# Attention keys taken from normalised rows with folded biases, states stacked in half the columns, and a convolution with two taps of one image per product

### What does this kernel compute?

```python
xn = x * scale + shift                                   # batch norm, per channel
y = conv3x3_depthwise(xn, conv_w, padding='SAME') + conv_b
h = y @ lin_w.T + lin_b                                  # per pixel, 64 -> 64
h = concatenate([cls_tok, h], axis=1)                    # 1 + 4096 tokens per image

hn = layernorm(h)                                        # (h - mean) / sqrt(var + eps), no gain, no bias
q, k, v = split(hn @ Wqkv + bqkv)
M = where(i >= j, 0.99 ** (i - j), 0)
h = h + ((q @ k.T) / sqrt(64) * M) @ v

hn = layernorm(h)
logits = hn @ Wr + br
gates = softmax(top2(logits))
h = h + sum_over_top2(gate * (relu(hn @ W1[e] + b1[e]) @ W2[e] + b2[e]))
```

### What was edited?

- Keys: scores need q·k and the state needs k⊗v. With k = hn Wk + bk, the score q·k is (q Wk^T)·hn + q·bk. The product Wq Wk^T is folded ahead of the groups, and one is added to each element of hn (`onef`), while the weights are adjusted by an offset so that the biases come out of the products with those raised rows. So the rows hn + 1 stand in place of the keys: `hnT` in the scores, and `ktok`, a ScalarE copy of `hn`, in the state. The k product, the v product with its turn, and the turn of k are gone; v is computed token-major by four products.
- States: the state is 128x64 (one image's block above the other's). The products for it write halves of the output partitions; the attention output is in two banks, one per image.
- Convolution: each image b of a pair has its own 128-partition tile, its channels once as they are and once shifted up by one image row (a copy by DMA). One product of a 128x64 weight does two taps (rows dy and dy+1) of one image; six passes per image cover nine taps. The early taps on ScalarE and VectorE are gone.
- The input x is loaded into `work` and `b2s`; the second pair's padded images lie in the experts' tile `wall`, so the experts' weights are loaded after the last convolution, and `b2s` after the second pair was shifted. The second pair is normalised over four steps of the pipeline.

```diff
-        state = sb("state", [P, 2 * STEPS, P])
-        state0 = sb("state0", [P, P])
+        state = sb("state", [P, 2 * STEPS, C])
+        state0 = sb("state0", [P, C])
...
+        def pass_view(g, n, b):
+
+            y0 = g % GPP * ROWS_G + n // 3
+            return image(g // GPP, b)[:, y0:y0 + ROWS_G, n % 3:n % 3 + IMG]
+
+        def last_part(g):
+
+            return min(PARTS - 1, (g % GPP * ROWS_G + ROWS_G) * PARTS // IMG)
...
                 for n in range(PARTS):
-                    y = slice(n * IMG // PARTS, (n + 1) * IMG // PARTS)
-                    sp.dma_start(xs[:, q, y, :], x[q].rearrange("p (y x) -> p y x", x=IMG)[:, y, :]
+                    y = part_rows(n)
+                    sp.dma_start(raw[q][:, y, :], x[q].rearrange("p (y x) -> p y x", x=IMG)[:, y, :]
                                  ).then_inc(x_in[q][n], 16)
-
-            sp.wait_ge(zeroed, 6)
+            sp.wait_ge(zeroed, 9)
+
+            def shift(q):
+                for n in range(PARTS):
+                    sp.wait_ge(img_ok, 2 * (q * PARTS + n + 1))
+                    y0, y1 = n * IMG // PARTS, (n + 1) * IMG // PARTS + (n == PARTS - 1)
+                    for b in range(2):
+                        sp.dma_start(image(q, b)[halves_of[1 - b], y0:y1, :],
+                                     image(q, b)[halves_of[b], y0 + 1:y1 + 1, :]).then_inc(shifted[q][n], 16)
+            shift(0)
             sp.dma_start(slots[EMPTY:SLOTS], empty[:, 0:ROW0]).then_inc(filled, 16)
+            shift(1)
             sp.dma_start(b2s[:], b2_row.to_broadcast([P, E * C])).then_inc(weights_in, 16)
-
-            sp.wait_ge(img_ok, PAIRS * PARTS)
-            sp.dma_start(wall[:], experts).then_inc(weights_in, 16)
             sp.dma_start(slots1.rearrange("(n p) c -> p n c", p=P),
                          empty[:].unsqueeze(1).to_broadcast([P, SLOTS1 // P, ROW1])).then_inc(filled1, 16)
+            sp.wait_ge(s_conv, 2 * GROUPS)
+            sp.dma_start(wall[:], experts).then_inc(weights_in, 16)
...
             def taps(g):
                 if later(g):
                     pe.wait_ge(s_hT, g)
-                for tap in range(EARLY, TAPS):
-                    pe.matmul(ps_conv[:, :], wtap[:, tap - EARLY, :], tap_view(g, tap), start=tap == EARLY,
-                              stop=False, skip_group_check=True)
-                pe.wait_ge(s_early, EARLY * (g + 1))
-                m = pe.matmul(ps_conv[:, :], linT[:], early[:], start=False, stop=True, skip_group_check=True)
-                m.then_inc(s_conv, 1)
+                q, n = g // GPP, last_part(g)
+                pe.wait_ge(img_ok, 2 * (q * PARTS + n + 1))
+                pe.wait_ge(shifted[q][n], 32)
+                for j in range(PASSES):
+                    for b in range(2):
+                        m = pe.matmul(ps_conv[b * C:(b + 1) * C, :], wtap[:, j, b, :], pass_view(g, j, b), start=j == 0,
+                                      stop=j == PASSES - 1, skip_group_check=True)
+                        if j == PASSES - 1:
+                            m.then_inc(s_conv, 1)
...
-            def kv(g):
+            def values(g):
                 pe.wait_ge(s_hnT, g + 1)
 
                 if later(g):
-                    pe.wait_ge(s_am, 2 * g)
                     pe.wait_ge(s_vtok, g)
-                for n, bank, done in ((1, ps_k, s_kmm), (2, ps_v, s_vmm)):
-                    pe.matmul(bank[:, :], wq[:, n, :], hnT[:], start=True, stop=True).then_inc(done, 1)
+                    pe.wait_ge(s_h2, g)
+                for s in range(STEPS):
+                    m = pe.matmul(ps_v[:, s * P:(s + 1) * P], hnT[:, s * P:(s + 1) * P], wq[:, 2, :],
+                                  start=True, stop=True)
+                m.then_inc(s_vmm, 1)
...
-            def turn_kv(g):
-                pe.wait_ge(s_v, g + 1)
-                for s in range(STEPS):
-                    m = pe.transpose(ps_v[:, s * P:(s + 1) * P], vT[:, s * P:(s + 1) * P], ident)
-                m.then_inc(s_vturn, 1)
-                pe.wait_ge(s_k, g + 1)
-                pe.wait_ge(s_h, min_groups(g, 2))
-                for s in range(STEPS):
-                    m = pe.transpose(ps_tok[:, s * P:(s + 1) * P], kT[:, s * P:(s + 1) * P], ident)
-                m.then_inc(s_kturn, 1)
-
...
                 for s in range(STEPS):
-                    m = pe.matmul(ps_p[:, s * P:(s + 1) * P], ktok[:, s * P:(s + 1) * P],
-                                  vtok[:, s * P:(s + 1) * P], start=True, stop=True)
-                m.then_inc(s_pmm, 1)
+                    for b in range(2):
+                        cols = slice(s * P + b * C, s * P + (b + 1) * C)
+                        m = pe.matmul(ps_p[b * C:(b + 1) * C, s * C:(s + 1) * C], ktok[:, cols], vtok[:, cols],
+                                      start=True, stop=True)
+                        if s == STEPS - 1:
+                            m.then_inc(s_pmm, 1)
...
+                pe.wait_ge(s_state, STEPS * g + STEPS - 1)
                 for s in range(STEPS):
                     c0 = s * P
-                    m = pe.matmul(ps_o[:, c0:c0 + P], qT[:, c0:c0 + P], state_at(g, s), start=False,
-                                  stop=s == STEPS - 1, skip_group_check=True)
-                m.then_inc(s_omm, 1)
+                    for b, bank in ((0, ps_o), (1, ps_v)):
+                        d = slice(b * C, (b + 1) * C)
+                        m = pe.matmul(bank[:, s * C:(s + 1) * C], qT[d, c0:c0 + P], state_at(g, s)[d, :],
+                                      start=False, stop=s == STEPS - 1, skip_group_check=True)
+                        if s == STEPS - 1:
+                            m.then_inc(s_omm, 1)
...
-            pipeline((0, taps), (1, kv), (0, turn_h), (1, q), (1, turn_kv),
+            pipeline((0, taps), (1, values), (0, turn_h), (1, q),
                      (1, scores), (3, ranks), (2, turn_hn2), (1, products),
                      (2, router), (1, attend), (0, turn_hn))
...
                     for s in range(lo, hi):
-                        v.wait_ge(s_state, 2 * STEPS * g + 2 * s)
-                        for b in range(2):
-                            d = slice(b * C, (b + 1) * C)
-                            v.scalar_tensor_tensor(state_at(g, s + 1, last=True)[d, d], state_at(g, s)[d, d], DECAY,
-                                                   ps_p[d, s * P + b * C:s * P + (b + 1) * C], ALU.mult, ALU.add
-                                                   ).then_inc(s_state, 1)
+                        v.wait_ge(s_state, STEPS * g + s)
+                        v.scalar_tensor_tensor(state_at(g, s + 1, last=True), state_at(g, s), DECAY,
+                                               ps_p[:, s * C:(s + 1) * C], ALU.mult, ALU.add).then_inc(s_state, 1)
...
             def residual(g):
-                v.wait_ge(s_omm, g + 1)
-                part = h2[:, home(g)]
-                v.scalar_tensor_tensor(part, ps_o[:, :].rearrange("p (t c) -> p t c", c=C),
-                                       kc[:, K_QDEC:K_QDEC + 1], part, ALU.mult, ALU.add).then_inc(s_h2, 1)
+                v.wait_ge(s_omm, 2 * (g + 1))
+                for b, bank in ((0, ps_o), (1, ps_v)):
+                    part = h2[:, home(g), b::2, :]
+                    m = v.scalar_tensor_tensor(part, bank[:, 0:STEPS * C].rearrange("p (s c) -> p s c", c=C),
+                                               kc[:, K_QDEC:K_QDEC + 1], part, ALU.mult, ALU.add)
+                m.then_inc(s_h2, 1)
...
                      (0, sums1), (0, center1),
-                     (1, masked(0)), (3, ranked), (1, masked(1)), (3, counted), (-1, early_taps(1, 2)),
+                     (1, masked(0)), (3, ranked), (1, masked(1)), (3, counted),
                      (1, states(0, 2)), (2, logits), (0, roots1),
                      (1, states(2, STEPS)), (0, scaled1), (3, picked), (1, residual), (3, slots_summed),
-                     (-1, early_taps(2, EARLY)), (3, slots_out))
+                     (3, slots_out))
...
+            def normalise(q, n):
+                act.wait_ge(x_in[q][n], 16)
+                for b in range(2):
+                    d = halves_of[b]
+                    act.activation(image(q, b)[d, 1:1 + IMG, 1:1 + IMG][:, part_rows(n), :], raw[q][d, part_rows(n), :],
+                                   ACT.Identity, bias=bn_s[d, 7:8], scale=bn_s[d, 5:6]).then_inc(img_ok, 1)
+            for n in range(PARTS):
+                normalise(0, n)
...
+            def keys(g):
+                act.wait_ge(s_ln1, LN * (g + 1))
+                if later(g):
+                    act.wait_ge(s_pmm, 2 * g)
+                act.activation(ktok.rearrange("p (t c) -> p t c", c=C), hn, ACT.Identity, bias=onef[:]
+                               ).then_inc(s_ktok, 1)
...
-            pipeline((2, square2), (0, h_bias), (1, kv_back), (0, h_back), (1, q_back), (-1, first_tap),
```

(94 more changed lines are left out.)

111 lines of the change are left out of this document (49 added, 62 removed).

### What does the profiler show before the change?

How to read it: one execution, slowest core, us unless ns; L and a number is a source line. 1 busy time by engine, 2 the same in 40 slices (tenths; PEclk the granted TensorE clock), 3 DMA queues, 4 the chain that set the end, 5 groups by cost and what they waited for, 6 DMA issues and landing times.

```text
span 851.3 us, 17962 instructions
## 1 busy us (share of the span) xinstructions
PE 721.6 (85%) x4714; PEld 489.6 (58%) x4714; DVE 622.3 (73%) x2363; ACT 449.9 (53%) x1558; POOL 465.6 (55%) x462
## 2 busy tenths in 40 slices
PE   1799999999999975489988887778879999999940
PEld 1356766667766655235765555555447777777620
DVE  4348999999999987814777678888537778777720
ACT  3456655666655552006987757676126555555510
POOL 0000444555444455640777777666617777777775
PEclk9899999999999997598999989999889999999975
DMA  7199990000000000122333323331032232233200
GB/s 264 75 341 174 189 143 15 18 19 18 19 15 15 16 18 18 32 58 47 83 81 84 79 69 76 70 72 35 8 104 63 75 77 74 73 77 84 77 20 0
DMA packets 88878, 61.24 MB, mean 72 GB/s; under 512 B 39369, under 2 KB 81268, under 8 KB 88548
## 3 DMA queue, kind: packets, MB, share of 16 engines
q1 hardware_dynamic: 71506, 41.96, 23.0%
q0 software_dynamic: 14656, 17.92, 7.1%
q10 hardware_dynamic: 2642, 0.52, 0.3%
HBM read 30.33 MB, written 33.24 MB: 75 GB/s over the span
## 4 chain that ended last, share of the span: by engine, by line
PE 51%; DVE 22%; issue 8%; POOL 7%; DVEq 6%; ACTq 2%; DMA 2%; ACT 1%; SPq 1%; POOLq 0%
PE ps_conv L607 10%; PE ps_turn L747 8%; POOL out L573 6%; DVE img L1318 4%; PE ps_q L784 3%; PE ps_k L784 3%; DVE img L1325 3%; DVEq L1310 3%; PE ps_o L694 2%; PE ps_q L669 2%; DVE img L1271 2%; DVE img L1274 2%; PE ps_p L681 2%; PE ps_conv L610 2%; DVE img L1268 2%
## 5 line engine op out<-in xcount | busy, mean ns | idle before, releaser
L548 POOL DMA_INDIRECT slot_rows<-rows,posi x128 | 143.7, 1122 | 199.5 <-DVE rows L996 163.4
L747 PE MATMUL ps_turn<-kc 128*128 128x512 f32 x416 | 219.4, 628 | 13.0 <-DMA second_rows<-img,ydst 5.7
L564 POOL DMA_INDIRECT second_rows<-img,ydst x160 | 159.3, 995 | 89.2 <-issue 45.4
L1318 DVE SCALAR_TENSOR_TENSOR img<-b2s,img 64x64 f32<-64x64 f32 (+1 forms) x544 | 147.8, 282 | 62.8 <-issue 31.5
L573 POOL DMA_INDIRECT out<-img,ydst x160 | 156.4, 978 | 66.9 <-issue 45.4
L1528 ACT COPY work<-wall 128x192 f32 x216 | 58.7, 348 | 75.3 <-issue 55.9
L747 PEld LDWEIGHTS ps_turn<-kc 128*128 128x128 f32 x416 | 70.2, 201 | 40.4 <-issue 35.8
L1412 ACT ACTIVATE norms<-norms 128x64 f32<-128x64 f32 x256 | 61.6, 244 | 60.1 <-DVE norms L1031 60.1
L607 PE MATMUL ps_conv<-img,wtap 128*128 128x512 f32 x192 | 88.8, 613 | 0.5 <-DVE ctop L901 0.5
L607 PEld LDWEIGHTS ps_conv<-img,wtap 128*128 128x128 f32 x192 | 36.8, 199 | 41.3 <-issue 41.3
L1490 ACT ACTIVATE img<-img 128x64 f32<-128x64 f32 x160 | 56.8, 427 | 0.0
(11 more groups left out here) (238 smaller groups left out, 1451.9 us busy)
## 6 DMA issues: line engine op xcount, KB each, us to landing
second_rows<-empty SPq DMA_DIRECT2D x1, 10800.0 KB, 85.4
img<-second_rows SPq DMA_DIRECT2D x40, 270.0 KB
wall<-experts SPq DMA_DIRECT2D x1, 6144.0 KB, 19.3
wall<-x SPq DMA_DIRECT2D x8, 512.0 KB, 9.7
img<-slot_rows SPq DMA_DIRECT2D x96, 35.5 KB
second_rows<-img,ydst POOLq DMA_INDIRECT x160, 2.4
out<-img,ydst POOLq DMA_INDIRECT x160
img<-slot_rows SPq DMA_DIRECT2D x128, 17.8 KB
```

Of the source, the lines that this page charges most:

```text
L548: nc.gpsimd.indirect_dma_start(slots, bass.IndirectOffsetOnAxis(posi[home(g)][:, t:t + 1], 0), rows[home(g)][:, t, :], None).then_inc(s_se ...
L564: nc.gpsimd.indirect_dma_start(slots1, bass.IndirectOffsetOnAxis(ydst[r][:, k:k + 1], 0), xin[r][:, k, :], None, bounds_check=last_slot, o ...
L747: pe.matmul(ps_turn[:, :], ident, kc[:, 0:W], start=True, stop=True)
L1318: m = v.scalar_tensor_tensor(acc, b2s[half, bass.ds(e, C)], weight(block_)[half], acc, ALU.mult, ALU.add)
```

### How long did it take before?

| | before |
|---|---|
| median of 3 runs | 854.15 us |
| the profiled execution's own time | 853.02 us |
| its span | 851.3 us |
| TensorE matmul busy (PE) | 721.6 us, 85% |
| TensorE weight load busy (PEld) | 489.6 us, 58% |
| VectorE busy (DVE) | 622.3 us, 73% |
| ScalarE busy (ACT) | 449.9 us, 53% |
| GpSimd busy (POOL) | 465.6 us, 55% |
| mean granted TensorE clock | 0.94 of full speed |

### Did it help?

Change in run time: -2.5%.

| | before | after |
|---|---|---|
| median | 853.88 us (4 runs, 853.0 to 854.52) | 832.63 us (4 runs, 831.06 to 833.74) |
| span of the profiled execution | 851.3 us | 830.9 us |
| TensorE busy | 721.6 us | 686.2 us |
| VectorE busy | 622.3 us | 593.4 us |
| ScalarE busy | 449.9 us | 435.5 us |

The ratio is 0.975, with a 95% interval of 0.9732 to 0.9769: 21.2 us less.

A forecast was written before the change was run, and what follows sets the result against it. TensorE was taken to set the pace of the sixteen groups, with VectorE nearly full. Groups falling from 18.05 to 16.0 us save 32 us, less 4 at the start: net 28 faster, 826 us, range 811 to 845.

The forecast's parts named there:

- 2.0 us less in each of sixteen groups: Group building: 16.0 us expected per group, 2.0 less, so 32 us over sixteen groups.
- TensorE set the group before: Group building: TensorE sets the pace, busy for 99.64 of 100 us, with VectorE at 96.24.
- products for different halves of the output partitions overlap at 512 columns: Convolution: twelve 64-row-output products overlap in pairs; if not, 10.3 us per group and about 890 us; slower 0.09.
- The forecast of 5.16 us: Convolution per group on TensorE: six pairs of products take 5.16 us, 0.85 less than 6.01.
- the k product and the two turns go: TensorE per group: the k product's 0.86 us and both turns, 0.44 us each, are saved.
- narrower key-value and state products save another 0.9 us: TensorE per group: key-value and state products in halves save an estimated 0.9 us.
- VectorE loses 2.4 us: VectorE per group: two early taps of 0.75, state updates 1.0, split residual 0.1; 2.4 off 17.4 us, 15.0 left.
- 0.7 us of waiting for ScalarE's q comes back: TensorE per group: the turns filled the wait for q, so some 0.7 of 3.5 us returns idle; 15.2 us.
- two almost full engines cost each other something, 16.0 instead of 15.2 us: Group building: TensorE and VectorE, equally full, hand work back and forth, so 16.0 us per group is expected.
- the start costs 4 us: Before the first convolution: image halves, two shifting copies behind the input loads and weight folding cost an estimated 4 us.

### Why the forecast of a faster kernel held, and why the saving was 21 us and not 28

The forecast was 826 us, 28 less than before, from 2.0 us less in each of sixteen groups against 4 us at the start. The kernel took 832.63 us, ratio 0.975 (0.9732 to 0.9769), 21.2 us less than before.

**The main cause.** TensorE and VectorE both lost work in each group, and the steady group became 1.31 us shorter, 16.74 instead of 18.05 us. The fifteen intervals from the first to the last convolution became 21.8 us shorter together, what follows the last convolution gained 3.3, and the start gave 4.7 back: 25.1 us gained where 32 were forecast. The shortfall is that a group lost 1.31 us and not 2.0. Of the 21.8 us, 2.6 beyond the steady rate come from the last interval, 20.75 us before and 16.88 after: there, seven VectorE instructions that run once held TensorE up for 1.43 us in the kernel before, its granted clock fell to 0.50 for 2.7 us, and the new kernel has slack for them. The forecast had no such term; this part of the saving was luck. Each part of the change was timed alone. The attention's part (keys taken from the normalised rows, four state updates for eight) brought 14.0 us, a group of 17.28. The convolution's part (paired products, no early taps) brought 8.5 us, a group of 17.52. With the convolution's part alone the group lost just what TensorE lost, 0.53 us, and TensorE stayed full (17.46 of 17.52 us). With the attention's part alone no engine is full: VectorE is busy for 16.54 of 17.28 us, TensorE for 16.19.

**That TensorE set the group before: right.** It was busy for 17.99 of 18.05 us.

**That products for different halves of the output partitions overlap at 512 columns: right, and this was the step on which the sign hung.** The convolution came down from 6.01 to 5.30 us. With the same products in the order "all of image 0, then all of image 1" it took 8.79 us, the group 19.64, and the kernel 882.39 us, slower than before. The forecast of 5.16 us was 0.14 short. Its evidence was thinner than told: it said that sixteen 64-column passes of the expert products take about half of what the pace gives, but their 0.69 us are four fifths of the 0.86 us by the pace, and come near half only once the drain of the last pass is taken off (a pass of this shape has a record of 0.22 us).

**That the k product and the two turns go: right, 0.86 and 1.00 us of TensorE, counted to the next start; 0.86 and 0.88 were forecast.** Not counted was that v's product, now four small ones, takes 1.16 us instead of 0.97, that q's takes 1.02 instead of 0.86, since its drain now stands alone ahead of a wait, and that the router's products and the turn of the normalised rows take 0.1 us more each.

**That narrower key-value and state products save another 0.9 us: wrong; it was 0.3.** The key-value products went from 0.97 us (start to the next start, 175.31 to 176.28) to 0.64 (169.20 to 169.84). The products of q with the state went only from 1.14 to 1.04, and the masked scores' products by v rose from 1.73 to 1.82. The records show why halving the columns did not halve these. Records of the kernel after, 100 to 200 us (min, median and max ns, then the weights' and the moving tile's shapes):

```profile
L708 PEld LDWEIGHTS ps_p<-work x96: 132/138/138, 101.8 to 186.4; 128*64 128x64 f32 x96
...
L730 PEld LDWEIGHTS ps_o<-state,work x48: 182/188/189, 105.3 to 190.2; 64*128 64x128 f32 x48
L730 PE MATMUL ps_o<-state,work x48: 272/272/320, 105.3 to 190.2; 64*128 64x64 f32 x48
...
L694 PE MATMUL ps_q<-work x44: 272/272/373, 99.8 to 184.2; 64*128 64x128 f32 x44
```

The state products move 64 columns over weights 128 wide, and a pair starts every 0.11 us:

```profile
173.16 0.27 PE L730 MATMUL ps_o<-state,work 64*128 64x64 f32 x1
...
173.27 0.27 PE L730 MATMUL ps_o<-state,work 64*128 64x64 f32 x1
```

The scores' pairs, which move 128 columns over weights of the same width, have the same pace, and so had the products of the masked scores by v before the change: sixteen passes of 64 columns over weights 128 wide in 1.73 us, 0.11 each. The pace goes by the width of the weights there, which fits a limit set by the weight load. The key-value products have weights 64 wide, and their sixteen passes took 0.64 us to the next product. The Trainium skill ("TensorE: Matmul & The Clock Gate", section "LDWEIGHTS (loading the stationary operand)") puts a load at its number of columns divided by 1.2, in ns, an estimated 107 ns for 128 columns. The pace of 0.11 us in this trace agrees; the records of these loads are longer, 0.18 us, and overlap.

**That VectorE loses 2.4 us: too much; it lost 2.0** (17.41 to 15.39 us a group). The taps were counted at 0.75 us each, their records' length. Two such operations put back into the changed kernel added 1.15 us of busy time, not 1.5, as records of neighbours overlap.

**That 0.7 us of waiting for ScalarE's q comes back: right as far as it went, but it was not the only such wait.** TensorE idles 1.1 us a group, 0.67 of it ahead of the scores and up to 0.37 ahead of the turn of h. Eight transposes put back at the first place, 0.81 us of TensorE's time, made the group 0.14 us and the kernel 2.3 us longer: that time is idle, and in the changed kernel those turns would cost next to nothing.

**That two almost full engines cost each other something, 16.0 instead of 15.2 us: right in sign, wrong in its sizes and in the path.** The forecast has in it 14.5 us of work on TensorE and 1.5 us of idle time, the wait for q and this loss together. The group after is 16.74 us, with 15.66 us of work on TensorE and 1.1 of idle time. So TensorE's idle time was smaller than allowed for, and the shortfall shows as its work, 1.1 us more than forecast, by the terms above. Still neither engine's sum sets the group, for VectorE is busy for only 15.39 us and TensorE can take 0.81 us more at little cost. What sets it is a round of waits, and ScalarE, which the forecast left out of this loss, stands in it although it is busy for only 9.56 us. A piece of the chain of waits of the kernel after (start us, length us) goes from VectorE's centred rows over ScalarE's squares and its copy of the convolution's result (L1493) to the turn of h, q's product and q's copy (L1451):

```profile
193.96 0.70 DVE norms L1083
...
194.69 2.03 ACT norms L1456 x16
...
197.24 0.58 ACT work L1493
...
197.87 0.66 PE ps_tok L758 x4
198.52 0.87 PE ps_q L686 x2
...
199.42 0.59 ACT work L1451
```

With q's product and copy moved ahead of the turn of h and the copy behind it, and nothing else changed, the kernel took 827.4 us, 5.3 less, and a group 16.1 to 16.5 us in most cases. That the gain was about half of what was expected (9 to 14 us) shows a second round close behind; there TensorE still waited 0.24 us for q's copy, and 0.52 us for VectorE ahead of the key-value products. Which instructions make up that second round was not tested.

**What the shorter convolution itself is worth in the changed kernel.** With 16.54 us of work on VectorE the group was 17.28 us both with the new convolution (two idle VectorE operations added) and with the old one (attention's part alone), though TensorE's work differed by 0.51 us. So beside the new attention the convolution's part pays by what it takes off VectorE, 0.54 us a group, and what it takes off TensorE buys nothing further, as far as this one pair of runs shows. In the kernel before it was the other way round: there TensorE was full, and the convolution's part alone brought what it took off TensorE, 0.53 us, though VectorE lost 1.09.

**That the start costs 4 us: right, 4.7, in part for another reason than told.** The forecast named halved images, folding, and copies queued behind the loads. In the trace the first convolution waits for the class token's chain and not for the copies, and in this chain the second root waits until 23.38 us behind eight half-image instructions of 1.26 us on ScalarE; before, it ran at 18.47 us. With the convolution's part alone, where nothing is folded, that root ran at 23.00 us and the first convolution started at 27.28, 6.0 us later than before (there it waited for some VectorE instructions behind that root too). With the attention's part alone, which has the folding and whole images, the first convolution started at 22.89, 1.6 us later. So the halved images are enough for the whole delay, and the folding is hidden behind them.

### What carries over to other kernels?

When two engines are both above 95% busy in a pipeline, as here (99.6 and 96.2%), count what a change takes from each, and then look at what the removed work stood in front of: work that filled a wait is worth only what is left of it. Price a narrowed product by the wider of its two sides, the moving columns and the weights' columns, and price operations of VectorE by the distance between starts and not by their records. Once no engine is full, the order in which small copies stand in line on a half-idle engine can be worth as much as another cut in work: here 5 us for two swaps. Look too for intervals that are not like the others: one of fifteen gave 3.9 of the 21.8 us.

### What did the runs show of the hardware beyond what was expected?

- Products for different halves of the output partitions overlap even when they are not neighbours in the program: with six products (twelve passes) of one half followed by six of the other, 24 passes of 0.43 us took 8.65 us, as if about four of them ran beside others. The Trainium skill ("TensorE: Matmul & The Clock Gate", section "Part 3: Packing small matmuls — row/col tiling") says that products start and end strictly in program order; a strict order of starts would leave room for the overlap of only about one pass at the switch, 0.4 us and not 1.7, so here the measurement decides.
- The same section says that weight loads overlap running products only where the row group differs. In the paired convolution all products use all 128 rows, and the trace shows two loads in each slice of 0.43 us while four records of products are open, so loads overlap running products here without a different row group, and the measurement decides.
- One ScalarE instruction (a scaled copy of the image) over 64 partitions and 1,024 elements takes 1.26 us, as long as one over 128 partitions (1.23 us): cutting the images into halves doubled that work at the start.
